# A mixture-of-experts kernel: one short chunk per expert placed ahead of the loop over 11-segment expert chunks

### What does this kernel compute?

```python
gate_scores = jax.nn.softmax(gate_logits, axis=-1)          # (64, 4)
topk_w, topk_i = jax.lax.top_k(gate_scores, 2)
...
mask[1, L_head:L_head + L_wrist] = 0.0                      # 21 tokens
mask[2, :L_head] = 0.0                                      # 21 tokens
for e in range(4):
    h = gelu(context_c @ ew1[e] + eb1[e])
    y = h @ ew2[e] + eb2[e]
    out = out + w_be[:, e][:, None, None] * mask[e][None, :, None] * y
shared = gelu(context_c @ sw1 + sb1) @ sw2 + sb2
x = x + ffn(out + shared, ...)
```

### Which lines change?

Each expert gets one chunk of fixed size (9, 4, 4 and 9 segments, that is 198, 88, 88 and 198 columns) that runs before the loop; the loop takes the expert's remaining segments in chunks of 11 as before. The four short chunks have their own code on each engine, with constant weight addresses; their entries follow the others in the table. Several small VectorE operations are added to the table's computation, and the split of shared chunk 12 moves from behind the table's end to just behind the slots' addresses.

```diff
+LEAD = (9, 4, 4, 9)
+NR = (2 * 3 * NB + E * (SLOTS - 1) - sum(LEAD) - 2 * (LEAD[1] // 2 + 1)) // SLOTS
+NRMIN = -(-(2 * 2 * NB + 2 * LEAD[0] // 3 - sum(LEAD)) // SLOTS)
...
-        R0 = NS1
+        R0 = NS1 + E
...
 # TensorE
-            first_expert = expert_of(0)
-            hidden_expert(0, 0, first_expert)
+            def lead(e):
+                size = LEAD[e] * SEG
+                pe.wait_ge(x_staged, e + 1)
+                hidden(NS1 + e, e, lambda xp, db: xs[:, e % 2, 2 * xp + db, 0:size], size)
+
+            def output_lead(e):
+                output(NS1 + e, e, e % 2, LEAD[e] * SEG)
+
+            lead(0)
             output(NS1 - 1, SH, 1)
+            for e in range(1, E):
+                lead(e)
+                output_lead(e - 1)
...
 # VectorE, the table
             link(nc.vector.tensor_tensor(G[:, 17, :], psg[0:NB, 8:8 + E], G[:, 24, :], ALU.mult))
+            link(nc.vector.tensor_tensor(G[:, 17, :], G[:, 17, :], G[:, 21, :], ALU.subtract))
...
-            link(nc.vector.scalar_tensor_tensor(G[:, 22, :], G[:, 19, :], float(SLOTS), G[:, 22, :],
-                                                ALU.mult, ALU.add))
+            link(nc.vector.tensor_tensor(G[:, 23, :], G[:, 22, :], G[:, 21, :], ALU.is_lt))
+            link(nc.vector.scalar_tensor_tensor(G[:, 17, :], G[:, 19, :], float(SLOTS), G[:, 21, :],
+                                                ALU.mult, ALU.subtract))
+            link(nc.vector.tensor_tensor(G[:, 16, :], lead_at, G[:, 17, :], ALU.subtract))
+            link(nc.vector.tensor_tensor(G[:, 16, :], G[:, 16, :], G[:, 23, :], ALU.mult))
+            link(nc.vector.tensor_tensor(G[:, 22, :], G[:, 22, :], G[:, 17, :], ALU.add))
+            link(nc.vector.tensor_tensor(G[:, 22, :], G[:, 22, :], G[:, 16, :], ALU.add))
...
-            nc.vector.tensor_copy(tv[:, :, 0:SLOTS], fa.rearrange("p (r j) -> p r j", j=SLOTS)).then_inc(at_ready, 1)
+            link(nc.vector.tensor_copy(lead_tab, fa[:, NR * SLOTS:NSLOT]))
+            nc.vector.tensor_copy(tv[:, :, 0:SLOTS],
+                                  fa[:, 0:NR * SLOTS].rearrange("p (r j) -> p r j", j=SLOTS)).then_inc(at_ready, 1)
+            splits(12, 0)
             dve.wait_ge(at_ready, 1)
...
             nc.vector.tensor_copy(tab[:, NR * ROW + 3:NR * ROW + 4], G[0:1, 27, 2:3]).then_inc(slots_ready, 1)
 
-            splits(12, 0)
             splits(13, 1)
...
 # VectorE, the chunks
-            splits(R0, 0, RC)
+            splits(NS1, 0, LEAD[0] * SEG)
             dve.wait_ge(spare_ready, 1)
+            for e in range(1, E):
+                splits(NS1 + e, e % 2, LEAD[e] * SEG)
+                add_lead(e - 1)
...
 # GpSimd
-            stage_columns(0, 0)
-            stage_columns(1, 1)
+            stage_lead(0)
+            stage_lead(1)
             pool.wait_ge(c0_mm, 1)
...
+            stage_lead(2)
+            stage_lead(3)
+            expert_loops(pool, 0, stage_columns)
```

More of the change, by code:

```diff
@@ L51 @@
 KEPT0 = (0, 0, 1, 0)
-NR = (2 * 3 * NB + E * (SLOTS - 1)) // SLOTS
-NRMIN = -(-2 * 2 * NB // SLOTS)
-NSLOT = NR * SLOTS
+LEAD = (9, 4, 4, 9)
+NR = (2 * 3 * NB + E * (SLOTS - 1) - sum(LEAD) - 2 * (LEAD[1] // 2 + 1)) // SLOTS
+NRMIN = -(-(2 * 2 * NB + 2 * LEAD[0] // 3 - sum(LEAD)) // SLOTS)
+LEAD_AT = tuple(NR * SLOTS + sum(LEAD[:e]) for e in range(E))
+NSLOT = -(-(NR * SLOTS + sum(LEAD)) // 4) * 4
 ROW = SLOTS + 1
@@ L109, in program @@
         vals = sb("vals", [P, MG, 4], F16)
-        tab = sb("tab", [1, NR * ROW + 4], I32)
+        tab = sb("tab", [1, NR * ROW + 4 + NSLOT - NR * SLOTS], I32)
+        lead_tab = tab[:, NR * ROW + 4:NR * ROW + 4 + NSLOT - NR * SLOTS]
         xtab = sb("xtab", [1, NSLOT], I32)
@@ L152, in program @@
         G = lease[0:NB, 0:28 * E].rearrange("p (n e) -> p n e", e=E)
+        lead_at = lease[0:NB, 200:200 + E]
         gcnt = lease[0:NB, 28 * E:28 * E + E * NCNT].rearrange("p (e n) -> p e n", n=NCNT)
@@ L1126, in expert_of, with bias @@
                 return eng.value_load(tab[0:1, bass.ds(r * ROW + SLOTS, 1)], min_val=0, max_val=E - 1)
[L1128 to L1133, removed]
+            def bias(n, e, parity, size):
+                act.wait_ge(y_done, n + (NS1 + 1))
+                if not (isinstance(n, int) and n < 2):
+                    act.wait_ge(y_free, n - 1)
                 for db in range(DB):
                     i = nc.scalar.activation(
-                        ytmp[:, bass.ds(parity, 1), db, 0:RC].rearrange("p o c -> p (o c)"),
-                        psy2[:, bass.ds(parity, 1), db * RC:(db + 1) * RC].rearrange("p o c -> p (o c)"),
+                        ytmp[:, bass.ds(parity, 1), db, 0:size].rearrange("p o c -> p (o c)"),
+                        psy2[:, bass.ds(parity, 1), db * size:(db + 1) * size].rearrange("p o c -> p (o c)"),
                         ACT.Identity, bias=b2[:, bass.ds(e * DB + db, 1)], scale=1.0 / WS)
@@ L1141, in _ @@
             act.wait_ge(slots_ready, 1)
-            gelus(R0, expert_of(act, 0), RC)
-            store(NS1 - 1, 1)
+            for e in range(E):
+                gelus(NS1 + e, e, LEAD[e] * SEG)
+                if e == 0:
+                    store(NS1 - 1, 1)
+                else:
+                    bias(e - 1, e - 1, (e - 1) % 2, LEAD[e - 1] * SEG)
             def step(r, parity):
@@ L1149, in step @@
                 gelus(r + R0, expert_of(act, r), RC)
-                bias(r - 1, 1 - parity)
-            last, parity, other = expert_loops(act, 1, step)
+                if r == 0:
+                    bias(E - 1, E - 1, (E - 1) % 2, LEAD[E - 1] * SEG)
+                else:
+                    bias(r + (E - 1), expert_of(act, r - 1), 1 - parity, RC)
+            last, parity, other = expert_loops(act, 0, step)
             gelus(last + (R0 + 1), SH)
-            bias(last, parity)
+            bias(last + E, expert_of(act, last), parity, RC)
             gelus(last + (R0 + 2), SH)
@@ L1187, in hidden_expert @@
             def hidden_expert(r, parity, e):
-                pe.wait_ge(x_staged, r + 1)
+                pe.wait_ge(x_staged, r + (E + 1))
                 hidden(r + R0, e, lambda xp, db: xs[:, parity, 2 * xp + db, 0:RC], RC)
@@ L1303, in step @@
                 hidden_expert(r, r % 2, e)
-                output(r + (R0 - 1), before, (r - 1) % 2, RC, between)
+                if r == 0:
+                    output_lead(E - 1)
+                else:
+                    output(r + (R0 - 1), before, (r - 1) % 2, RC, between)
                 if r == 14:
@@ L1312, in tab_value @@
                 return pe.value_load(tab[0:1, NR * ROW + at:NR * ROW + at + 1], min_val=0, max_val=1)
-            e = first_expert
-            for r in range(1, NRMIN - 1):
+            e = None
+            for r in range(NRMIN - 1):
                 e = step(r, e, pack if r == 20 else None)
@@ L1561, in _ @@
             link(nc.vector.tensor_tensor(total, G[0:1, 19, E - 1:E], G[0:1, 18, E - 1:E], ALU.add))
-            link(nc.vector.tensor_scalar(ce[:, 0, 0:NR // 2], siota[0:1, 0:NR:2], total, None, ALU.is_lt))
-            link(nc.vector.tensor_reduce(even, ce[:, 0, 0:NR // 2], AX.X, ALU.add))
+            link(nc.vector.tensor_scalar(ce[:, 0, 0:(NR + 1) // 2], siota[0:1, 0:NR:2], total, None, ALU.is_lt))
+            link(nc.vector.tensor_reduce(even, ce[:, 0, 0:(NR + 1) // 2], AX.X, ALU.add))
             link(nc.vector.tensor_scalar(even, even, -2.0, 1.0, ALU.mult, ALU.add))
@@ L1666, in _, with add, add_lead @@
             regs = [dve.alloc_register(f"slot_address{j}") for j in range(SLOTS)]
+            def add(n, parity, slots, weight):
+                cols = [dve.snap(x, min_val=0, max_val=COLS - SEG) for x in regs[0:slots]]
+                dve.wait_ge(y_taken, n + (NS1 + 1))
+                if not (isinstance(n, int) and n == 0):
+                    dve.wait_ge(y_free, n)
+                for j in range(slots):
+                    at = acc[:, :, bass.ds(cols[j], SEG)]
+                    y = ytmp[:, bass.ds(parity, 1), :, j * SEG:(j + 1) * SEG].rearrange("p o d c -> p (o d) c")
+                    i = nc.vector.scalar_tensor_tensor(at, y, wrow[:, bass.ds(weight + j, 1)], at,
+                                                       ALU.mult, ALU.add)
+                i.then_inc(y_free, 1)
             def add_slots(r, parity):
                 dve.load(regs, tab[0:1, bass.ds(r * ROW, SLOTS)])
[L1671 to L1680, removed]
-            splits(R0, 0, RC)
+                add(r + E, parity, SLOTS, r * SLOTS)
+            def add_lead(e):
+                at = LEAD_AT[e] - NR * SLOTS
+                dve.load(regs[0:LEAD[e]], lead_tab[0:1, at:at + LEAD[e]])
+                add(e, e % 2, LEAD[e], LEAD_AT[e])
+            splits(NS1, 0, LEAD[0] * SEG)
             dve.wait_ge(spare_ready, 1)
+            for e in range(1, E):
+                splits(NS1 + e, e % 2, LEAD[e] * SEG)
+                add_lead(e - 1)
             def step(r, parity):
                 splits(r + R0, parity, RC)
```

(41 more changed lines are left out.)

### Where does the old version spend its time?

One profiled execution on the slowest core, in us unless ns is written; L12 is line 12 of the kernel. 1 busy time (PEld: TensorE's weight loads), 2 busy tenths in 40 slices (PEclk: granted clock), 3 DMA queues, 4 the chain that ended last, 5 costly groups with the idle time before them and its releaser, 6 DMA issues.

```text
span 573.8 us, 16960 instructions
## 1 busy us (share of the span) xinstructions
PE 563.2 (98%) x5098; PEld 501.7 (87%) x5099; DVE 407.7 (71%) x1083; ACT 262.8 (46%) x576; POOL 181.2 (32%) x537
## 2 busy tenths in 40 slices
PE   8999999999899999999999999999999999999995
PEld 5888888886789999999999999999999998866784
DVE  5969987775945678686767688776655655768675
ACT  6666757723234343443434344343534344546360
POOL 0260000000782535344343514425252410387000
PEclk9999999999999999999999999999999999999998
DMA  8722245101000223321000000000000000291232
GB/s 267 245 97 73 75 151 176 57 2 38 1 2 3 97 89 112 111 112 39 1 3 2 3 1 4 1 2 5 3 1 3 3 4 4 87 365 65 77 110 81
DMA packets 28478, 36.90 MB, mean 64 GB/s; under 512 B 4762, under 2 KB 24115, under 8 KB 28132
## 3 DMA queue, kind: packets, MB, share of 16 engines
q1 hardware_dynamic: 28292, 35.57, 18.4%
q0 software_dynamic: 96, 0.20, 0.1%
HBM read 27.30 MB, written 8.53 MB: 62 GB/s over the span
## 4 chain that ended last, share of the span: by engine, by line
PE 91%; DVE 5%; issue 1%; ACT 1%; DMA 1%; SPq 0%; DVEq 0%; POOL 0%; ACTq 0%; POOLq 0%
PE ps_out L1204 41%; PE ps_hidden L1174 40%; PE ps_hidden L604 3%; PE ps_hidden L653 1%; PE ps_out L624 1%; DVE hbuf L1394 1%; DVE hbuf L1392 1%; DMA W<-in_sw 1%; PE ps_hidden L688 1%; PE ps_out L1253 1%; PE ps_turn L637 1%; PE ps_out L616 1%; PE ps_small L637 1%; DVE X L794 1%; DVE ytmp L1555 0%
## 5 line engine op out<-in xcount | busy, mean ns | idle before, releaser
L1204 PE MATMUL ps_out<-hbuf,W 128*128 128x242 f16 (+2 forms) x2304 | 250.9, 269 | 1.9 <-DVE hbuf L1394 1.9
L1204 PEld LDWEIGHTS ps_out<-hbuf,W 128*128 (+1 forms) x2304 | 225.1, 98 | 20.0 <-issue 2.2
L1044 ACT ACTIVATE h<-ps_hidden,b 128x242 f32<-128x242 f32 (+1 forms) x384 | 155.4, 466 | 70.9 <-PE ps_hidden L1174 64.5
L1802 POOL COPY xs<-X 128x88 f16 x352 | 127.9, 412 | 175.9 <-PE ps_hidden L1174 173.7
L1174 PE MATMUL ps_hidden<-xs,W 128*128 128x242 f16 x1536 | 164.0, 267 | 0.0
L1174 PEld LDWEIGHTS ps_hidden<-xs,W 128*128 x1536 | 150.1, 98 | 8.9 <-issue 0.5
L1394 DVE TENSOR_TENSOR hbuf<-h,hbuf 128x484 f16<-128x484 f32 (+2 forms) x192 | 129.8, 676 | 7.5
L1678 DVE SCALAR_TENSOR_TENSOR acc<-ytmp,wrow,acc 128x44 f32 (+1 forms) x352 | 65.6, 260 | 88.6 <-ACT ytmp L1135 82.9
L1392 DVE CAST hbuf<-h 128x484 f16<-128x484 f32 (+2 forms) x192 | 84.6, 440 | 14.4 <-ACT h L1044 13.6
L1174 PE MATMUL ps_hidden<-X,W 128*128 128x256 f16 (+1 forms) x768 | 87.3, 273 | 1.2 <-DVE W L1377 1.0
L1135 ACT ACTIVATE ytmp<-ps_out,b 128x242 f32<-128x242 f32 (+1 forms) x64 | 26.1, 460 | 133.6 <-PE ps_out L1204 133.6
(11 more groups left out here) (305 smaller groups left out, 314.1 us busy)
## 6 DMA issues: line engine op xcount, KB each, us to landing
stage<-in_ew SPq DMA_DIRECT2D x16, 512.0 KB, 3.9
stage<-in_xR SPq DMA_DIRECT2D x8, 512.0 KB, 3.8
moved_rows<-stage SPq DMA_DIRECT2D x8, 512.0 KB, 2.6
X<-moved_rows SPq DMA_DIRECT2D x8, 512.0 KB, 9.9
out_rows<-X SPq DMA_DIRECT2D x16, 256.0 KB, 2.2
W<-in_xT SPq DMA_DIRECT2D x7, 512.0 KB, 9.3
W<-in_fw SPq DMA_DIRECT2D x1, 2304.0 KB, 11.9
W<-in_sw SPq DMA_DIRECT2D x4, 256.0 KB, 4.2
```

Source lines behind the costliest of these rows:

```text
L1044: i = nc.scalar.activation(h32[:, j, k * size:(k + 1) * size], ps1[j][:, k * size:(k + 1) * size], ACT.Gelu_apprx_tanh, bias=b1[:, bass.ds ...
L1204: mm = pe.matmul(out, w2(e, wp, hb, db), h, start=(n == 0), stop=(n == 3 * HB - 1))
L1802: i = nc.gpsimd.tensor_copy(xs[:, parity, :, j * SEG:(j + 1) * SEG], X[:, :, bass.ds(cols[j], SEG)])
```

### How long did it take before?

| | |
|---|---|
| time, median of 3 | 575.2 us |
| profiled execution: time / span | 575.54 us / 573.8 us |
| TensorE (PE) busy | 563.2 us, 98% of the span |
| VectorE (DVE) busy | 407.7 us, 71% |
| ScalarE (ACT) busy | 262.8 us, 46% |
| GpSimd (POOL) busy | 181.2 us, 32% |
| chain that ended last | PE 91%, DVE 5% |
| granted TensorE clock, mean | 0.996 |

### Faster or slower?

Change in run time: -2.7%.

The changed kernel took 559.33 us (median of 4 runs, 559.0 to 560.9) against 575.25 us: a ratio of 0.9726, 95% interval 0.9703 to 0.9749, or 15.9 us less. The forecast was 6.7 us less.

A forecast was written before the change was run, and what follows sets the result against it. The prediction took TensorE's columns to bound the kernel where the change acts. For three chunks gone it summed 575.2 - 5.9 (chunks less leads) - 1.5 (moved split) + 0.7 (added operations, short chunks) = 568.5 us, range 557 to 579.

The forecast's parts named there:

- TensorE's columns are the time: Expert chunks on TensorE: they follow each other without a gap, so the time there is the number of columns.
- The price of a layer: Expert layers on TensorE: 0.02 us per column, about 0.1 us fixed; full chunk 9.92 us, four leads add 23.9 us.
- three chunks go: Expert loop: of 32 full chunks three go as the likeliest count, two next; three with the leads give -5.9 us.
- the gain hangs on the fill: Expert loop: an expert loses a chunk only if its last chunk holds no more segments than its lead.
- The way to lose that the forecast named: Expert loop: both four-segment leads save no chunk, only two chunks go, +4.0 us, 578.4 us in all; slower had 0.29.
- The moved split, -1.5 us: Before output 12: TensorE idles 1.9 us behind a split that waits for the table's end; moving it takes off 1.5 us.
- the gather would just fit: GpSimd's first gather: it comes some 4.5 us later with the table's end and should fit just behind output 12.
- The added operations and the tight schedule, +0.7 us: Table and leads: added table operations, and short chunks that give the other engines less time, cost +0.7 us together.

### Why was the prediction wrong?

The mechanism was right and one term of the sum was mis-sized: the number of full chunks that the leads (the short chunk put ahead for each expert) save. The measured outcome, 559.33 us for 575.25, is 28 full chunks of 242 columns in place of 32 and four short ones: 4 x 9.92 us off, 23.84 us on, 15.84 us net of the 15.9 measured.

A segment is 22 columns, a full chunk 11 segments. Below, the expert stretch is the time from the hidden layer of shared chunk 11 to the first matmuls behind the expert loop, and output 12 is the output layer of shared chunk 12.

- **That TensorE's columns are the time: right.** It was 98% busy on both sides, and its busy time fell by as much as the span. With the leads of experts 1 and 2 widened from 4 to 6 segments the expert stretch grew by 3.5 us, the price of the columns alone. With expert 0's lead cut from 9 to 6 segments one full chunk came back and the stretch grew by 6.3 us: 7.3 by the columns, less 1.0 for a gap that went.
- **The price of a layer: right.** From layers of 4.96 us at 242 columns and 5.24 at 256 the forecast had 8.2 us for a lead of 198 columns and 3.8 us for one of 88. The trace shows 2 x 4.08 and 2 x 1.88 us. The layer is 48 matmuls, so 103.3 ns each at 242 columns, of which the columns at the granted 2.4 GHz are 100.8: 2.5 ns fixed, and 1.88 us / 48 = 39.2 ns at 88 columns is 36.7 plus the same 2.5. The Trainium skill, "TensorE: Matmul & The Clock Gate", section "Wait — 56ns, not 53.3ns?", has this fixed 2.5 ns for back-to-back matmuls at the 2.4 GHz clock; the trace agrees at both widths.
- **That three chunks go: wrong, and this is the step that failed.** The forecast listed -15.8 us for four, -5.9 for three and +4.0 for two, and took three as the likeliest because a lead of 4 segments was held to save a chunk less often than not. That treated the fill of the last chunks as chance. It is set by the inputs: the gate picks the experts 10, 51, 6 and 61 times, their segments are 30, 102, 12 and 183, and the last chunks of 11 hold 8, 3, 1 and 7. Each is at most its expert's lead of 9, 4, 4 or 9, so all four are saved: the trace has 1344 hidden matmuls of 242 columns, 48 to a chunk, where it had 1536. The rows of the trace before do not tell the fill, as an empty segment is copied, multiplied and added like a full one; the reference's gate tells it without a run. With four in the place of three the same sum gives 558.6 us.
- **That the gain hangs on the fill: right, and shown.** With every expert picked 32 times the last chunks hold 8, 9, 9 and 8, the leads of 4 save nothing, and the count goes from 30 chunks to 28 plus the leads. The kernel before then took 556.20 us and the changed one 557.62; in the expert stretch the change cost 3.8 us. The way to lose that the forecast named, both small leads failing, is this case, with the +4.0 it had.
- **The moved split, -1.5 us: right in sign, and about right in size.** The 1.9 us wait before output 12 went, and with it 0.16 us by which that layer was longer. In its place TensorE waits 0.84 us before the first lead for GpSimd, whose gather waits for the table's end; the table's last operation starts at 154.6 us for 149.9 before, the first copy at 157.5 for 152.0. So the forecast that the gather would just fit was off by a little. With the split moved alone the kernel took 1.4 us less (0.4 to 2.4).
- **The added operations and the tight schedule, +0.7 us: near in size, but for another reason than the two given.** The six table operations that lie ahead of the matmul that doubles the table's rows cost TensorE nothing: they fill idle time of VectorE, of which 1.1 of 2.2 us are left. The seventh may be part of the 0.84 us, since it lies ahead of the table's end; no run separates that. And the short chunks cost 0.21 us once, ahead of the first full chunk, where no other engine is late and TensorE's own sequencer loads a register while an output of 88 columns runs. With leads of 6 segments there, 132 columns, this gap was gone.

For the expert stretch the terms add up: -15.84 for the chunks, -1.29 up to the start of the first expert layer, +0.05 because that layer is longer than its columns (by 0.16 us after, 0.11 before) and +0.40 for the second gap and the longer layer behind it make -16.68 us; the traces show -16.63.

### What carries over to other kernels?

Where work is cut in fixed chunks by group and the engine is full, price the chunks and the filler from the rows, then get the fill from the data before guessing: here one division of four counts separated a 16 us gain from a 4 us loss. A short chunk ahead of the loop is worth its time only if the group's remainder fits in it, and every segment beyond the remainder is paid for. A choice of chunk sizes that was made on one set of inputs should be tried on another fill before it is called faster.

### What did the runs show of the hardware that was not expected?

Loading addresses from a table into an engine's registers is not small beside the work that they address. With the split moved alone, GpSimd's load of the 11 addresses of the first expert chunk took 1.49 us in its sequencer (L1797, 153.80 to 155.29 us), all of it between the table's end and the first copy. The load for the next chunk took 2.51 us beside the first chunk's copies, and the chain has 1.02 us of it. TensorE was busy until 158.9 us and waited only for the last copies, 0.7 us. In the changed kernel the load of the first lead's nine addresses took 2.27 us (154.84 to 157.11 us), and GpSimd's timeline shows the idle time around it:

```profile
157.49 3.67 POOL L1856 COPY xs<-X 128x88 f16 x13 [5.16 <-issue]
```

The table's last operation ended at 154.7 us, and the first copy starts 2.8 us after it. TensorE's load of a single expert number ahead of the first full chunk took 0.47 us, with the gap of 0.21 us behind it.
